# Running the first batch's retention inside the second half of the cross-attention loop, rotation's swapped products on GpSimd

**Profile.** One profiled execution on the slowest core, in us unless ns is written; L12 is line 12 of the kernel. 1 busy time (PEld: TensorE's weight loads), 2 busy tenths in 40 slices (PEclk: granted clock), 3 DMA queues, 4 the chain that ended last, 5 costly groups with the idle time before them and its releaser, 6 DMA issues. The chain is left out here.

```text
span 1316.4 us, 22848 instructions
## 1 busy us (share of the span) xinstructions
PE 1235.0 (94%) x7502; PEld 655.4 (50%) x7502; DVE 964.3 (73%) x1987; ACT 677.1 (51%) x1411; POOL 170.8 (13%) x181
## 2 busy tenths in 40 slices
PE   7889999999999999999999679878599999999998
PEld 3434444444444444444444344443467666666664
DVE  6588777777777777777778688797887576656567
ACT  4565454544544545545444223343367666666661
POOL 1100000000000000000000155440460000000022
PEclk9999999999999999999999889888699999999999
DMA  7265655646555464555643700000476576656663
GB/s 289 79 187 128 184 147 148 171 117 183 131 160 166 125 179 120 172 156 139 175 120 69 280 1 1 1 1 1 165 269 234 220 263 231 227 181 247 251 208 123
DMA packets 170960, 205.65 MB, mean 156 GB/s; under 512 B 141175, under 2 KB 141687, under 8 KB 153760
## 3 DMA queue, kind: packets, MB, share of 16 engines
q1 hardware_dynamic: 158416, 125.52, 33.2%
q0 software_dynamic: 12496, 79.51, 16.8%
HBM read 158.53 MB, written 14.16 MB: 131 GB/s over the span
## 5 line engine op out<-in xcount | busy, mean ns | idle before, releaser
L72 PE MATMUL bank<-arena_sb 128*128 128x512 f16 (+2 forms) x1840 | 635.2, 346 | 12.8 <-DVE arena_sb L476 5.3
L73 PE MATMUL bank<-arena_sb 128*128 128x512 f16 (+2 forms) x1840 | 635.0, 346 | 0.0
L74 PE MATMUL bank<-arena_sb 128*128 128x512 f16 (+2 forms) x1840 | 634.8, 346 | 0.0
L72 PEld LDWEIGHTS bank<-arena_sb 128*128 128x128 f16 (+1 forms) x1840 | 180.1, 98 | 176.3 <-issue 10.9
L74 PEld LDWEIGHTS bank<-arena_sb 128*128 128x128 f16 (+1 forms) x1840 | 180.2, 98 | 157.4 <-issue 0.8
L73 PEld LDWEIGHTS bank<-arena_sb 128*128 128x128 f16 (+1 forms) x1840 | 180.2, 98 | 155.9 <-issue 0.6
L446 ACT ACTIVATE arena_sb<-arena_sb 128x1 f32<-128x1 f32 x128 | 26.0, 203 | 322.6 <-DVE arena_sb L642 322.6
L607 DVE SCALAR_TENSOR_TENSOR XN_sb<-XN_sb,arena_sb,bank 128x512 f32 (+1 forms) x128 | 95.6, 747 | 108.6 <-PE bank L74 106.8
L1751 DVE SCALAR_TENSOR_TENSOR arena_sb<-arena_sb 128x512 f16<-128x512 f32 x256 | 158.0, 686 | 17.8 <-ACT arena_sb L1610 11.0
L619 DVE SCALAR_TENSOR_TENSOR arena_sb<-arena_sb 128x512 f16<-128x512 f32 x128 | 88.1, 688 | 19.1 <-ACT arena_sb L455 18.1
L337 POOL DMA_DIRECT2D arena_sb<-ctx_t x32 | 17.1, 534 | 575.5 <-DVE arena_sb L482 563.4
(11 more groups left out here) (219 smaller groups left out, 1233.3 us busy)
## 6 DMA issues: line engine op xcount, KB each, us to landing
arena_sb<-fc SPq DMA_DIRECT2D x64, 1024.0 KB, 5.1
arena_sb<-ctx_t POOLq DMA_DIRECT2D x32, 1024.0 KB, 5.4
arena_sb<-ctx_n POOLq DMA_DIRECT2D x32, 1024.0 KB, 7.8
arena_sb<-w POOLq DMA_DIRECT2D x5, 1024.0 KB, 9.7
disp<-arena_sb SPq DMA_DIRECT2D x16, 256.0 KB, 3.1
arena_sb<-disp SPq DMA_DIRECT2D x7, 512.0 KB, 5.8
expert_out<-arena_sb SPq DMA_DIRECT2D x7, 512.0 KB, 3.3
arena_sb<-arena_sb SPq DMA_TRANSPOSE x128, 3.1
```

The source lines that it names most:

```text
L72: pe.matmul(out, left_hi, right_hi, start=first, stop=False)
L73: pe.matmul(out, left_hi, right_lo, start=False, stop=False)
L74: return pe.matmul(out, left_lo, right_hi, start=False, stop=last)
```

**Timings so far.**

| | before |
|---|---|
| time, median of 3 runs | 1319.23 us |
| the profiled execution's own time | 1318.3 us |
| its span in the profile | 1316.4 us |
| TensorE (PE) busy | 1235.0 us, 94% |
| VectorE (DVE) busy | 964.3 us, 73% |
| ScalarE (ACT) busy | 677.1 us, 51% |
| GpSimd (POOL) busy | 170.8 us, 13% |
| mean granted TensorE clock | 0.974 |

**Computes.**

```python
x = x + cross_attention(layernorm(x), ctx, W, b)      # ctx: 2 x 8192 x 512, softmax over 8192
x = x + retention(layernorm(x), ...)                  # 16 heads of 32, over 512 tokens
x = x + experts(layernorm(x), ...)                    # 8 experts, the best 2 for each token
...
# retention:
q, k, v = heads(x @ Wq + bq), heads(x @ Wk + bk), heads(x @ Wv + bv)
q, k = rotary_xpos(q, k)       # x * (cos * s) + rotate_half(x) * (sin * s)
ret = (q @ k.T * decay_mask) @ v
ret = group_norm_over_sequence_and_head(ret) * gn_w + gn_b
out = (silu(x @ Wg + bg) * ret) @ Wo + bo
```

**Modification.** Cross-attention and retention become one block without a barrier between them. The loop's second half (units 56 to 127) is written out unrolled, and units carry guest work: from unit 70 on, one of the 18 steps of the retention of tiles 0 to 3 is run on each engine after its own part of a unit, a new tile every 10 units; then batch 0's gates, group norm and output projection. Tiles 4 to 7 run after the loop, a new tile every 8 slots. q and k, already split, are turned by a DMA and no longer by TensorE; the copy of k for the state is the split one. The low parts of the masked scores and the state's decay go from GpSimd to VectorE; the swapped products of the rotation stay on GpSimd. The two float32 layouts of a context chunk have one buffer each instead of two, loaded in quarters, and the rotation tables are loaded tile by tile.

```diff
@@ -106,10 +106,7 @@
...
-        used = cross_attention(nc, t, shared, Arena(arena_t, ARENA))
-        nc.clear_and_free_semaphores(list(used.values()))
-        nc.all_engine_barrier()
-        used = retention(nc, t, shared, Arena(arena_t, ARENA))
+        used = attention(nc, t, shared, Arena(arena_t, ARENA))
@@ -194,28 +191,55 @@
...
+def attention(nc, t, s, arena):
...
     LEAD = 3
...
+    HALF = UNITS // BATCH
+    LAST = QT - 1
+    FIRST, PERIOD = 70, 10
+    LATE = 8
+    STEPS = 18
+    LATE_SLOTS = LATE * (LT - 1) + STEPS
+    HALVES = ("q", "k")
...
+    def place(i):
+        return 1 if i in (5, 7) else 0
+    def before(i):
+        return None if i in (0, 5) else i - 1 if i <= LT else i - 2
...
     def steps(engine, slot):
         for j in range(-LEAD, PAIR):
             slot(0, j)
-        with engine.Fori(1, PAIRS - 1) as i:
+        with engine.Fori(1, PAIRS // 2 - 1) as i:
             for j in range(PAIR):
                 slot(i, j)
-        for j in range(PAIR + 1):
-            slot(PAIRS - 1, j)
+        for i in range(PAIRS // 2 - 1, PAIRS):
+            for j in range(PAIR):
+                slot(i, j)
+        slot(PAIRS - 1, PAIR)
...
+    def early(n, step):
+        for r in reversed(range(STEPS)):
+            i, rest = divmod(n - FIRST - r, PERIOD)
+            if rest == 0 and 0 <= i < LT:
+                step(i, r)
+    def late(m, step):
+        for r in reversed(range(STEPS)):
+            i, rest = divmod(m - r, LATE)
+            if rest == 0 and 0 <= i < LT:
+                step(LT + i, r)
@@ -310,32 +404,75 @@
...
+            def step(i, r):
+                b = before(i)
...
+                        sp.wait_ge(sem["pv"], b + 1)
+                    sp.dma_start_transpose(turned_t[place(i)][h], flat[place(i)][h])\
...
+                early(n, step)
+            for m in range(LATE_SLOTS):
+                late(m, step)
...
+            def t_load(c, k):
+                if c:
+                    pool.wait_ge(sem["ct_hi"], (c - 1) * KD + k + 1)
+                    pool.wait_ge(sem["ct_lo"], (c - 1) * KD + k + 1)
+                pool.dma_start(ctx_t[:, k, :], t["ctx_t"][c][:, k, :]).then_inc(sem[f"ct_in{k}"], 16)
@@ -344,39 +481,105 @@
...
+            def swap(i, h):
+                z, b = place(i), before(i)
+                if h == "k":
+                    pool.wait_ge(sem["q_turn"], i + 1)
...
+                    if b is not None:
+                        pool.wait_ge(sem["s_lo"], GH * (b + 1))
+                pool.wait_ge(sem[f"{h}_b"], i + 1)
+                a, b, c = (pairs(r) for r in (work[z][:, 1, :], work[z][:, 0, :],
+                                              table[z][:, 2 * HALVES.index(h) + 1, :]))
+                for o in range(2):
+                    pool.tensor_tensor(a[:, :, o], b[:, :, 1 - o], c[:, :, o], ALU.mult)\
+                        .then_inc(sem[f"{h}_swap"], 1)
+            def step(i, r):
+                if r in (2, 4):
+                    swap(i, HALVES[r // 2 - 1])
+                if r == 5 and i < LT:
...
+                if n == 24:
+                    tables(0)
+                early(n, step)
...
+            for m in range(LATE_SLOTS):
+                late(m, step)
+                if m in (5, 13):
+                    tables(m // 8 + 6)
+            pool.wait_ge(sem["match"], TILES - 1)
+            for i in range(LT, TILES):
@@ -395,15 +598,118 @@
...
+            def step(i, r):
+                if r == 3:
+                    high(i, "q")
+                if r == 5:
+                    high(i, "k")
+                if r == 6:
+                    v_high(i)
+                if r in (9, 10):
+                    s_high(i, 2 * (r - 9))
+                if r == 13:
+                    result(i)
+                if r == 16 and i % QT < LAST:
+                    state_high(i)
@@ -562,37 +923,256 @@
...
+            def turn(i, h):
+                dve.wait_ge(sem[f"{h}_swap"], 2 * i + 2)
+                dve.wait_ge(sem[f"{h}_cos"], i + 1)
+                dve.tensor_tensor(row(i, h), row(i, h), work[place(i)][:, 1, :], ALU.add)\
+                   .then_inc(sem[f"{h}_turn"], 1)
...
+            def step(i, r):
+                if r in (1, 3):
+                    h = HALVES[r // 2]
+                    biases(i, h)
+                    cosine(i, h)
+                if r in (2, 4):
+                    h = HALVES[r // 2 - 1]
+                    turn(i, h)
+                if r == 5:
+                    biases(i, "v")
+                    low(i, "q")
+                if r == 6:
+                    low(i, "k")
+                if r == 7:
+                    v_low(i)
+                if r in (8, 9):
+                    mask(i, 2 * (r - 8))
+                if r in (10, 11):
+                    s_low(i, 2 * (r - 10))
+                if i % QT < LAST:
+                    if r == 11:
+                        grow(i)
+                    if r == 15:
+                        decay(i)
+                    if r == 17:
+                        state_low(i)
+                if r == 14:
+                    tile_stats(i)
@@ -641,11 +1219,50 @@
...
-            scale(1, TILES - 1, TILES)
-            x1(TILES - 1)
+            norm_low(dve, s, RET_BANKS[1], sem, 6, TILES + 6)
+            latent_apply(7)
+            norm_low(dve, s, RET_BANKS[1], sem, 7, TILES + 7)
+            moe_stats(3)
+            norm_mean(dve, s, moe, batch_tiles(0), 0)
+            for m in range(LATE_SLOTS):
+                late(m, step)
+                if m == 7:
+                    norm_rstd(dve, s, moe, batch_tiles(0), 0)
+                    for i in batch_tiles(0):
@@ -699,7 +1316,158 @@
...
+            def step(i, r):
+                if r < 3:
+                    project(i, "qkv"[r])
+                if r == 7:
+                    scores(i)
+                if r == 10 and i % QT < LAST:
+                    growth(i)
+                if r == 12:
+                    values(i)
...
+            def guest(n):
...
+                    for i in ((0, 1) if n == 67 else (2, 3)):
+                        norm_turn(pe, s, RET_BANKS[0], sem, i, TILES + i)
+                early(n, step)
+                if n in (110, 111, 113, 114):
+                    gates(n - 110 if n < 112 else n - 111)
+                if n == 116:
+                    head_means(0)
+                if 124 <= n < UNITS:
+                    out(n - 124)
...
+            for m in range(LATE_SLOTS):
+                late(m, step)
+                if m in (0, 1):
+                    norm_turn(pe, s, RET_BANKS[1], sem, 6 + m, TILES + 6 + m)
+                if 3 <= m < 7:
+                    gates(LT + m - 3)
+                if m == 32:
...
+                    moe_turns(0, 2, 3)
+                    pe.wait_ge(sem["gw_lo"], 1)
+                    logits(0, 1, 2, 3)
+            head_means(1)
+            out(4)
+            out(5)
+            out(6)
+            out(7)
+            pe.wait_ge(moe["xt_lo"], LT)
             pe.wait_ge(sem["means"], BATCH)
-            pe.wait_ge(sem["ret"], TILES)
```

More of the change, by code:

```diff
@@ L235, in cross_attention, with over @@
     recip, recip_s = arena.take([TILES]), arena.take([TILES])
-    zeros = arena.take([D])
-    acc = XN
+    bg, gn_w, gn_b = (arena.take([GROUPS]) for _ in range(3))
+    hstats = arena.take([GROUPS, QT * 6])
+    hmv = arena.take([GROUPS, 2])
+    sums = arena.take([2, GROUPS])
+    means = arena.take([2, GROUPS])
+    sq, hvar, hstd, hrstd, gscale, gshift, tmp = (arena.take([GROUPS]) for _ in range(7))
+    def over(at):
+        a = Arena(arena.tensor, arena.words)
+        a.at = at
+        return a
+    q32 = over(at_prob).take([4, SEQ])
+    zeros = over(at_bo).take([D])
+    one, two, three_, four = over(at_raw_w), over(at_qt), over(at_t), over(at_n)
+    table = [one.take([4, D]), three_.take([4, D])]
+    work = [one.take([4, D]), three_.take([4, D])]
+    flat = [{h: two.take([2 * D], F16) for h in HALVES}, {h: four.take([2 * D], F16) for h in HALVES}]
+    turned_t = [{h: two.take([2 * GROUPS, P], F16) for h in HALVES}, {h: four.take([2 * GROUPS, P], F16) for h in HALVES}]
+    v = [v_first, over(at_prob).take([2, D], F16)]
+    late_n = over(at_raw_n)
+    s_late = [(late_n.take([GH, D], F16), late_n.take([GH, D], F16)),
+              (four.take([GH, D], F16), four.take([GH, D], F16))]
+    gate = [work[0], over(at_pt).take([GROUPS, SEQ])]
+    late_t = over(at_raw_t)
+    gated_hi = [late_t.take([GROUPS, SEQ], F16), s_late[0][0]]
+    gated_lo = [late_t.take([GROUPS, SEQ], F16), s_late[0][1]]
+    acc = ret = XN
     bank = s["banks"]
@@ new lines, in _ @@
+            for n in range(1 - LEAD, UNITS + 1):
+                u = n + LEAD - 1
+                if u < UNITS:
+                    m, turn = u % 2, u % TURNS
+                    sp.wait_ge(sem["p_hi"], u + 1)
+                    sp.wait_ge(sem["p_lo"], u + 1)
+                    wait(sp, sem["av"], u - TURNS + 1)
```

(192 more changed lines are left out.)

1206 lines of the change are left out of this document (482 added, 724 removed).

**Predicted.** The prediction took TensorE to bound the cross-attention loop and waits between engines the retention; -84 - 8 - 1 + 70 + 8 = -15 us gave about 1304 us, between 1284 and 1326 us.

**Effect.** Change in run time: +4.6%.

The kernel after took 1383.55 us, the median of 4 runs (1381.63 to 1386.58), against 1321.45 us for the kernel before beside it: a ratio of 1.0462, 95% interval 1.0412 to 1.0511. It is slower by 62 us. The profiled execution took 1381.63 us, with a span of 1379.8 us and a mean granted TensorE clock of 0.948 (before: 0.974).

What follows compares the result with a forecast made beforehand.

Steps and rivals of the forecast that it cites:

- stalls of 8 us in the loop: In the cross-attention loop with guest work: 8 us allowed for stalls, from GpSimd's swapped pairs and VectorE's turn beside them.
- VectorE pacing the guest units: In the loop: VectorE, not TensorE, sets the pace, waiting in order for GpSimd's products; 0.4 us on 55 units, 22 us.
- TensorE's work in the loop: In the loop: 4 retention tiles at about 15 us each plus batch 0's output products add 70 us of TensorE's time.
- VectorE would fill 85 to 90% of the longer units: In the loop: about 18 us a tile on 10 units, with VectorE's own 74%, fills some 85 to 90%.
- What is saved behind the loop: Behind the loop: 4 tiles at 21 us, 84 us, plus 8 us empty start and 1 us won are removed.
- the empty start: Start of the retention at 730 to 735 us, TensorE 0.31 us busy of 5: 8 us saved for that whole start.
- the tail: After the retention: batch 0's output no longer lies there; set against longer waits for turned q and k, 1 us won.
- the tiles left over wait longer for turned q and k: Behind the loop: longer waits in the remaining tiles, taken as even with batch 0's output leaving the tail, 1 us won.
- The strongest way to the other side: VectorE paces guest units, 22 us, and last four tiles take 23 us, 8 us: about 1334 us; slower by over 1%: 0.17.

**Why the prediction was wrong.**

The prediction was 1304 us (range 1284 to 1326 us), faster by over 1%; the kernel took 1383.55 us against 1321.45 us, slower by 4.6%.

**The main cause.** In the same slot in which the turns of q and k are issued, GpSimd issues four loads of 256 KB, the rotation table of the next tile. The turns beside them take 6 to 20 us instead of 3 to 5 us, TensorE stops for 52.0 us in four places of the loop and waits 37.1 us for turned q and k behind it. With the same loads issued later, once the turns of q and k were through, the kernel took 1318.98 us, 0.28% faster than before: 65 us came back, 50.5 in the loop and 14.4 behind it, and these waits fell to 4.6 and 24.1 us. With the table loads left out it took 1315.7 us in one run.

**The step that failed: stalls of 8 us in the loop.** The prediction took 8 us for stalls, from the lengths of GpSimd's products and of VectorE's turn. It looked for the danger in the engines' busy time, and had no term for the DMA queues, though the change gave them two new turns and 1 MB of tables for each tile. The loop became 127.0 us longer. TensorE's idle time in it grew by 54.6 us where 8 us were forecast; the other 72.4 us are its busy time, 5.8 us of them are the lower clock: with the loads moved the same matmuls took that much less, at a granted clock of 1.00 instead of 0.94 from 440 us to the end of the loop. The danger that it did name, VectorE pacing the guest units, did not come: with the loads moved TensorE was busy for 78.89 of 80 us between 470 and 550 us, with VectorE at 68.94 us.

**TensorE's work in the loop: right.** 70 us of guest matmuls and 8 us of small stalls were forecast. With the table loads moved the loop ended 76.5 us later than before (803.0 against 726.5 us): 66.6 us of it are TensorE's busy time and 9.9 us its idle time. That VectorE would fill 85 to 90% of the longer units also held: 68.94 of 80 us is 86%.

**What is saved behind the loop: mis-sized.** The prediction counted 84 us for four tiles, 8 us for the empty start and 1 us for the tail, 93 us in all. With the loads moved the stage shrank by 76.2 us (209.6 to 133.4). Batch 0's four tiles had taken 75.2 us (results at 760.4 and 835.6 us), not 84. The empty start was not saved: the first result came 33.9 us after the loop's end before, and 35.5 us after it now, since a tile's whole chain must still be run through. And moving batch 0's output out of the tail gained nothing: from the last result to the experts it is 34.7 us before and 35.1 us now. The last three tiles gained 2.9 us (65.8 to 62.9 us). The prediction took it as even that the tiles left over wait longer for turned q and k while the tail gets shorter; but TensorE's idle time in this stage was 43.4 us for eight tiles before and 47.7 us for four with the loads moved, 24.1 us of it waits for the turns. This term of the sum alone was off by 17 us. So even without the jam the change would have stood at no gain: 76.5 us into the loop, 76.2 us out behind it.

**The strongest way to the other side** had the sign right with another mechanism: it put 30 us on VectorE's pace and its waits for GpSimd. With the swapped products moved to VectorE the kernel took 1361.73 us, so their place on GpSimd cost up to 22 us in this kernel: 9.5 us behind the loop, where VectorE had waited 7.6 us for GpSimd, and 13.7 us in the loop, where one tile's turns jammed less for a reason that stays open. VectorE did not pace the units of the loop: TensorE waited for it there only once for more than 1 us, 1.9 us. It is the smaller cause: with the products left on GpSimd and the loads moved, the time was 1318.98 us.

The rest adds up. Forecast -15 us; the jam +65 us, the stage behind the loop +17 us, the loop's own work -1.5 us: +65.5 us, and the spans' entries into the experts differ by 65.2 us.

**What to carry to other kernels.**

When a transfer is put where an engine will wait for it, list what else is on the DMA engines in that moment, from every queue: its landing time alone (3 us) says little beside 1 MB of loads that nobody needs yet. Loads that are needed only later (here 40 to 60 us later) belong behind the transfer that is needed next, and on an engine that runs ahead a slot number does not hold them there; a wait on the landing does. Work hidden under a full engine costs that engine's own time for it: here 76 us went into the loop and 76 us came out behind it, so there was nothing to win but the waits, and the chain of a first tile and the tail stayed as long as before.

**What the runs showed of the hardware.**

- The DMA engines lose throughput in a jam: with three turns in flight beside loads in packets of 4 KB, a turn's packet took 71 ns instead of 26 ns, a load's 338 ns instead of 174 ns, and all traffic together fell from 226 to 114 GB/s, so the jam outlasted the table loads by over 10 us (landed by 488 us, the jam went on until 500 us).
- Four table loads beside turns of the weights alone mostly did no such harm: issued three units later, those of three of the loop's four tiles landed in under 6 us, against 4.3 to 11.2 us beside the turns of q and k. In the other tile they took 6.0 to 8.2 us, and two turns of the weights beside them over 14 us. What sets that tile apart stays open.
- The swapped product of 256 elements with a stride of two took 847 ns on GpSimd in the loop and 418 ns on VectorE; on GpSimd it took 1283 ns (median) behind the loop.
